# A graph layer's kernel: the order of the one-hots and of the Strassen steps, and the engine that makes W's first high part

**Profile.** One profiled execution on the slowest core, in us unless ns is written; L12 is line 12 of the kernel. 1 busy time (PEld: TensorE's weight loads), 2 busy tenths in 40 slices (PEclk: granted clock), 3 DMA queues, 4 the chain that ended last, 5 costly groups with the idle time before them and its releaser, 6 DMA issues.

```text
span 439.2 us, 8773 instructions
## 1 busy us (share of the span) xinstructions
PE 428.7 (98%) x2510; PEld 238.9 (54%) x2510; DVE 323.8 (74%) x706; ACT 212.0 (48%) x453; POOL 225.7 (51%) x209
## 2 busy tenths in 40 slices
PE   8999999999999999998999999999999999999995
PEld 5445554555455455545665665565565566566544
DVE  4998889888989997787847766676774776765144
ACT  5477767776776557133523522432352352153433
POOL 5147667666762003925539726744852973675200
PEclk9999999999999999999999999999999999999999
DMA  8844232233123327213302322312031141921011
GB/s 277 290 73 110 96 123 39 107 98 121 47 100 104 119 46 154 33 28 64 107 17 45 120 31 39 110 30 51 17 112 29 41 126 17 157 30 31 15 46 73
DMA packets 38037, 35.96 MB, mean 82 GB/s; under 512 B 30335, under 2 KB 30716, under 8 KB 35950
## 3 DMA queue, kind: packets, MB, share of 16 engines
q1 hardware_dynamic: 32942, 30.66, 27.9%
q10 hardware_dynamic: 2592, 4.72, 3.6%
q0 software_dynamic: 2464, 0.11, 0.5%
HBM read 27.54 MB, written 1.38 MB: 66 GB/s over the span
## 4 chain that ended last, share of the span: by engine, by line
PE 87%; DVE 9%; issue 2%; DVEq 1%; ACT 1%
PE bank L1175 30%; PE bank L1335 28%; PE bank L1311 13%; DVE oh L1022 7%; PE bank L1359 5%; PE bank L1216 5%; PE bank L1196 2%; PE bank L1239 2%; PE bank L1247 1%; PE bank L1185 1%; DVE t L959 1%; PE bank L1203 1%; DVE oh L1017 1%; DVE acc L940 0%; ACT acc L670 0%
## 5 line engine op out<-in xcount | busy, mean ns | idle before, releaser
L1335 PE MATMUL bank<-Hb 128*128 (+1 forms) x700 | 164.7, 379 | 0.0
L1175 PE MATMUL bank<-whl,XT 128*128 128x512 f16 x600 | 141.7, 378 | 0.0
L1335 PEld LDWEIGHTS bank<-Hb 128*128 128x128 f16 x700 | 68.2, 98 | 65.2
L1022 DVE TENSOR_SCALAR oh<-iota,edges 128x210 f16<-128x210 f16 x240 | 99.1, 481 | 0.0
L565 POOL DMA_INDIRECT table<-code_i,table_at x76 | 75.7, 996 | 43.7 <-issue 43.7
L1175 PEld LDWEIGHTS bank<-whl,XT 128*128 128x128 f16 x600 | 56.5, 97 | 55.5
L491 POOL TENSOR_TENSOR Hb<-t,Hb 128x512 f32 (+1 forms) x30 | 34.7, 1156 | 94.1 <-ACT Hb L684 94.1
L684 ACT ACTIVATE Hb<-t 128x512 f32 (+1 forms) x30 | 18.9, 630 | 114.4 <-DVE t L959 59.5
L1017 DVE TENSOR_TENSOR oh<-iota,edges 128x768 f16<-128x768 f16 x40 | 48.8, 1219 | 29.1 <-PE bank L1216 29.1
L497 POOL TENSOR_TENSOR whl<-wf,whl 128x512 f16<-128x512 f32 x28 | 36.3, 1318 | 35.0 <-ACT whl L661 34.8
L1080 DVE TENSOR_TENSOR Hb<-bank,Hb 128x512 f16<-128x512 f32 x50 | 34.5, 691 | 14.6 <-ACT Hb L756 14.4
(11 more groups left out here) (112 smaller groups left out, 450.9 us busy)
## 6 DMA issues: line engine op xcount, KB each, us to landing
wf<-in_w_dram SPq DMA_DIRECT2D x16, 1024.0 KB
bias<-in_b_dram ACTq DMA_DIRECT2D x17, 256.0 KB, 3.3
table<-code_i,table_at POOLq DMA_INDIRECT x76
wf<-in_w_dram SPq DMA_DIRECT2D x2, 512.0 KB, 7.1
acc<-in_xt_dram SPq DMA_DIRECT2D x1, 1024.0 KB, 5.7
Hb<-in_x_dram SPq DMA_DIRECT2D x1, 1024.0 KB
out_dram<-Hb SPq DMA_DIRECT2D x4, 256.0 KB
Hb<-in_xt_dram SPq DMA_DIRECT2D x3, 320.0 KB, 5.0
```

Of the source, the lines that this page charges most:

```text
L1022: last = v.tensor_scalar(oht[:, par, j, :], iota1[:, 0:TW], edges[:, 1, ds(c, 1)], None, ALU.is_equal)
L1175: last = nc.tensor.matmul(dest[:, :], XT[:, k, xh, m * P:(m + 1) * P], whl[:, wslot, wh, k * D:(k + 1) * D], start=(k, xh, wh) == mm[0] an ...
L1335: last = nc.tensor.matmul(bank[nb][:, :], lhs[:, kb, nb * P:(nb + 1) * P], Hb[:, ds(slots[d], 1), kb, hl, :].rearrange("p a d -> p (a d)") ...
```

**Timings so far.**

| what | value |
|---|---|
| median of three runs | 440.39 us |
| profiled execution, its time | 440.94 us |
| its span | 439.2 us |
| TensorE matmul, busy | 428.7 us (98%) |
| VectorE, busy | 323.8 us (74%) |
| ScalarE, busy | 212.0 us (48%) |
| GpSimd, busy | 225.7 us (51%) |
| chain that ended last | TensorE 87%, VectorE 9%, issue 2% |

**Task.**

```python
# N = 625 nodes, D = 512, 2R = 16 weight matrices, E = 20625 edges
h_self = x @ W_self.T + b_self
H_all  = einsum('rod,nd->rno', W_rel, x) + b_rel[:, None, :]
agg    = segment_sum(H_all[rel, tails], heads) + segment_sum(H_all[rel + R, heads], tails)
y      = x + relu(h_self + agg)
out    = (y - mean(y)) / sqrt(var(y) + 1e-5)          # by rows
```

**Patch.** In the opening product VectorE makes the high part of W_self's first quarter of columns, and ScalarE does x's two pieces one after the other; a semaphore of its own says when that high part is there. In the relations two units "a" stand one or two pieces earlier among TensorE's pieces, VectorE gets a list of its own (DVE_STEPS), in which each step "h" whose result is due comes ahead of the one-hots that stood before it, and ScalarE takes units 1 and 2 out earlier among its other work.

```diff
--- before.py
+++ after.py
@@ -126,8 +126,11 @@
 
 
 
-P2 = [("a", 0), ("h", 0), None, ("h", 1), ("a", 1), None, ("h", 2), None, ("h", 3), ("a", 2), ("h", 4), None,
+P2 = [("a", 0), ("h", 0), ("a", 1), ("h", 1), None, None, ("h", 2), ("a", 2), ("h", 3), None, ("h", 4), None,
       ("a", 3), ("h", 5), None, ("h", 6), ("a", 4), None, ("h", 7), None]
+
+DVE_STEPS = [("h", 0), ("a", 0), ("h", 1), ("a", 1), ("h", 2), ("h", 3), ("a", 2), ("h", 4), ("h", 5), ("a", 3),
+             ("h", 6), ("h", 7), ("a", 4)]
 
 
 SORTED_AT = QUADS
@@ -280,6 +283,7 @@
         zeros_done = sem("zeros_done")
         x_hi = sem("x_hi")
         x_lo = sem("x_lo")
+        w_self_hi = sem("w_self_hi")
         w_hi = sem("w_hi")
         w_lo = sem("w_lo")
         w_sc = sem("w_sc")
@@ -614,7 +618,6 @@
 
             act.wait_ge(x_first, 16)
             x_high(0, 0, FIRST_X)
-            w_self_high(0)
             act.wait_ge(x_in[0], 16)
             x_high(0, FIRST_X, NP)
             for k in range(1, KD):
@@ -775,12 +778,12 @@
                     unit(0)
                     late_bias(rnd, k, odd)
                     late_high(rnd, k, odd, 0)
+                    unit(1)
                     for j in range(4):
                         t_high(rnd, k, odd, j)
-                    unit(1)
                     late_high(rnd, k, odd, 1)
+                    unit(2)
                     next_w((0, 1))
-                    unit(2)
                     next_w((2, 3))
                     unit(3)
                     late_high(rnd, k, odd, 2)
@@ -857,13 +860,19 @@
 
             def x_low(k):
 
-                dve.wait_ge(x_hi, 2 * k + 2 + (k == 0))
+                dve.wait_ge(x_hi, 2 * k + 1 + (k == 0))
                 v.scalar_tensor_tensor(XT[:, k, 1, :], x_stage[:, k, :], X_SCALE, XT[:, k, 0, :],
                                        ALU.mult, ALU.subtract).then_inc(x_lo, 1)
 
             def w_self_low(k):
 
-                dve.wait_ge(x_hi, 2 * k + 2 + (k > 0))
+                if k == 0:
+
+                    dve.wait_ge(ws_in[0], 16)
+                    v.tensor_scalar(whl[:, 1, 0, 0:D], wf[:, 1, 0:D], W_SCALE, None, ALU.mult).then_inc(w_self_hi, 1)
+                    dve.wait_ge(w_self_hi, 1)
+                else:
+                    dve.wait_ge(x_hi, 2 * k + 2)
                 v.scalar_tensor_tensor(whl[:, 1, 1, k * D:(k + 1) * D], wf[:, 1, k * D:(k + 1) * D], W_SCALE,
                                        whl[:, 1, 0, k * D:(k + 1) * D], ALU.mult, ALU.subtract)\
                     .then_inc(x_lo, 1)
@@ -1095,7 +1104,7 @@
 
                     u = (i + 1) * NB
                     up = (1 + par) % 2
-                    for what, j in filter(None, P2):
+                    for what, j in DVE_STEPS:
                         if what == "a":
                             if j + 2 < NB + ahead:
                                 one_hots(rnd * UPR + u + j + 2, u + j + 2, (up + j) % 2)
@@ -1188,11 +1197,15 @@
 
             for k in range(KD - 1):
                 for low, (xh, wh) in enumerate(((0, 0), (0, 1), (1, 0)) if k == 0 else ((0, 0), (1, 0), (0, 1))):
-                    pe.wait_ge(x_hi, 2 * k + 2 + (k > 0))
+                    if k == 0:
+                        pe.wait_ge(w_self_hi, 1)
+                        pe.wait_ge(x_hi, 1)
+                    else:
+                        pe.wait_ge(x_hi, 2 * k + 2)
                     pe.wait_ge(x_lo, 2 * k + low)
                     for m in range(NB):
                         if (k, low, m) == (0, 0, FIRST_X // P):
-                            pe.wait_ge(x_hi, 3)
+                            pe.wait_ge(x_hi, 2)
                         nc.tensor.matmul(bank[m][:, :], XT[:, k, xh, m * P:(m + 1) * P],
                                          whl[:, 1, wh, k * D:(k + 1) * D], start=(k, xh, wh) == (0, 0, 0),
                                          stop=False)
```

**Forecast.** The prediction took TensorE to bound the kernel nearly everywhere (busy 428.7 of 439.2 us). It summed 440.4 - 4.0 (first-take wait with issue) + 0.8 (one-hots) = 437.2 us, range 435.6 to 439.8, with nothing from the opening.

**Effect.** New time over old: 1.0317, so slower.

The changed kernel took 454.65 us, the median of four runs (452.74 to 455.20), beside 440.25 us for the kernel before on the same chip: a ratio of 1.0317 (95% interval 1.0283 to 1.0351). It is 3.2% slower, where 0.7% faster was forecast.

The account below looks back on a forecast made before the run.

Parts of the forecast that it names:

- Removing the wait for the first take: Six relations: taking the first Strassen step ahead of the one-hots removes TensorE's 3.7 us wait, 4.0 us with issue.
- The charge for the one-hots: Relations: one-hots moved after the first take, priced at 5.3 us, cost 0.1 to 0.2 us a relation, 0.8 in all.
- Where the wait would come back: Relations: VectorE takes the third step out about when TensorE wants the fourth, after two units' one-hots; 0.8 us in all.
- The way that the prediction named to the other side: Six relations: both units' one-hots wholly beside GpSimd delay the fourth step over 0.7 us each; 440.9 us, no separate chance.
- The opening: Opening product: gives nothing, since warm-up matmuls end at 5.76 us, after W's high part is ready at 5.53.
- the unit more that stands on TensorE ahead of the second step: Relations: one more unit of TensorE work before the second step; no separate size, included in the 4.0 us gain.

**Why the prediction was wrong.**

**What caused the 3.2%.** A take is VectorE's reading of a finished Strassen step out of the shared bank; unit 0's one-hots are those that VectorE's list has under ("a", 0). VectorE's new order lets these one-hots run between the takes of the first and the second step, beside a run of GpSimd operations without gaps. TensorE then waits for the second take before it can start the third step: 12.6 us over six relations, where it had waited 3.7 us for the first take. With VectorE's old order put back and all else of the change kept, the kernel took 436.81 us; with VectorE's new order alone in the kernel before, 454.43 us, against 454.65 us for the whole change.

**Removing the wait for the first take: right.** By the prediction, taking the first step ahead of the one-hots removes TensorE's wait for it. It was to fall from 3.7 us to nothing, and it did. VectorE takes the first step at once when TensorE is done with it.

**The charge for the one-hots: mis-sized, and this is the step that failed.** The prediction priced unit 0's one-hots after the first take at 5.3 us, the time they took where they had stood, and charged 0.8 us in all for what they delay. They took 7.9 us (313.67 to 321.55 in relation 4), and TensorE waited 12.6 us in all for the take behind them. By an estimate from the same rows, at 5.3 us the second take would have ended at some 320.2 (313.67 + 5.3 + the take's 1.27), just before TensorE was free for the third step at 320.36. The 2.6 us between the price and the time they took thus cover that relation's wait of 2.44 us.

The 4.35 us of the six small operations had been measured beside GpSimd's sums of the weights, which leave gaps of 0.18 us between them (three sums with their gaps are 4.3 us, two one-hots to each; that the gap lets the second one in was not tried by itself). In the new place they run beside the last sum, one low part of an H and four low parts of the sums, each following the other without a gap. There six one-hots and six GpSimd operations share the stretch: 6.85 us for six one-hots, some 1.14 each, where GpSimd's four low parts took 4.50 us, some 1.13 each. With GpSimd idle six take 1.19 us. In relation 1, where GpSimd was idle until 0.4 us after the small one-hots had begun, they took 4.95 us and the wait was 0.58. With GpSimd's four low parts cut to 16 columns of 512 in the changed kernel, the six took 3.12 us, no wait for a take was left, and the kernel took 434.37 us.

The Trainium skill, on the page "SBUF — State Buffer", section "Who interferes with whom", says that VectorE's operations in a two-port mode, which tensor_scalar can enter, and GpSimd's share a pair of ports that whichever issues first holds for its whole instruction. The trace agrees: 1.14 us for a one-hot (a tensor_scalar) beside GpSimd, 0.20 alone; no run here tells these ports from another way of holding each other up. By the same section of the Trainium skill a VectorE operation with at most one operand from SBUF, outside these modes, does not contend with GpSimd; the take, which reads a bank and a bias, agrees with 0.69 us beside a GpSimd sum and 0.68 with GpSimd idle.

**Where the wait would come back: named wrongly.** The prediction looked at the fourth step, after two units' one-hots. But one unit's one-hots already stand ahead of the second take, and TensorE has 3.5 us of other work between the second step's end (316.90) and the place of the third (320.36). The take ended at 321.46 + 1.27 = 322.73, 5.8 us after the second step. The way that the prediction named to the other side was of the right kind: one-hots wholly beside GpSimd, so that the wait only moves. But it put that at over 0.7 us a relation and 440.9 us (0.7 in six relations gives 440.6); it was 2.1 us a relation, at the third step, and the clock fell besides.

**The clock: not in the sum.** The prediction had no term for TensorE's clock. After four of the six waits the granted clock was 0.76 over seven microseconds, with TensorE at 1.2 GHz in part of them. From third step to third step a relation took 38.7 us where the clock stayed and 40.15 to 40.42 where it fell, against 36.96 in the kernel before. The account of the span's 14.3 us: the first third step comes 1.1 us earlier (203.31, before 204.42), since the old wait of 1.46 us there is gone and the new one is 0.58; five relations at 38.7 instead of 36.96 cost 8.7 us; the three falls among them 198.34 - 5 x 38.7 = 4.8 us, 1.6 each; and the stretch from the last third step to the end, with the fourth fall, 1.9 us (51.85 us, before 49.98). By this estimate the waits are worth some 7.6 us and the falls some 6.7. In the traces of the relations, falls came only in the two kernels with the long waits, so that both costs hang on VectorE's order; no run had the waits without any fall.

**The opening: right in the time, and in its reason only in part.** It was to give nothing, as the warm-up matmuls hold the first product longer than W's high part does. Alone, this part took 440.16 us beside 440.18. But the 5.76 us that the prediction took for the warm-up's end is a modelled one; the product started at 5.59 in the kernel before, 0.06 us after W's high part, and at 5.55 after the change. The warm-up's length differs from one profiled execution to another: it was 4.45 us in those two, and 3.96 in the one with only VectorE's order changed, where the product started at 5.46 and had waited 0.19 us for W's high part. So the high part can count, by a few tenths of a microsecond that the kernel's time does not show.

**What the prediction did not price by itself:** it named the unit more that stands on TensorE ahead of the second step, but gave the gain to both moves together. With VectorE's old order put back the first take comes as late as before, and yet no wait of TensorE's matmuls for it is left: the kernel is 3.4 us faster than before, 436.81 beside 440.18 us. The trace shows the unit in front of the second step; that it alone, without ScalarE's new order, gives the whole gain was not tried.

**What to carry to other kernels.**

When work moves on VectorE, price it by what GpSimd does at the new place, not at the old one: here VectorE's small operations advanced about one per GpSimd operation where GpSimd ran without gaps, 1.14 us each instead of 0.20. A short operation that TensorE waits for is safer ahead of such a run, or the run itself has to be kept away from it; moving more TensorE work ahead of the wait was the safe half of this change. Ask also what a new wait does to TensorE's clock: here four of six waits were followed by a fall, at some 1.6 us each by the account above.

**What the runs showed of the hardware that was not expected.**

The clock's fall does not follow from the wait's length alone: in the changed kernel two waits of TensorE lasted 2.44 us each, in relations 2 and 4, and the seven microseconds after them had 0.76 of the clock in one and 1.00 in the other. With VectorE's order alone changed, three of the six waits were followed by a fall, and its profiled span was 451.6 us, against 453.5 us with four in the changed kernel. What else decides it was not tried.
